# Cross attention with a feed-forward layer: the softmax product moved from GpSimd to VectorE

**Profiler page.** The page is one execution under the profiler, slowest core; times in us unless marked ns, Lnnn a source line. Parts: engine busy times, 40 slices in busy tenths (PEclk is TensorE's granted clock), DMA queues, the critical chain, the costliest instruction groups (busy, mean ns, idle before and its releaser), DMA issues.

```text
span 107.4 us, 1572 instructions; the slowest of 8 cores (105.9 to 107.4 us)
## 1 busy us (share of the span) xinstructions
PE 99.0 (92%) x512; PEld 73.6 (68%) x512; DVE 80.1 (75%) x134; ACT 70.2 (65%) x159; POOL 28.2 (26%) x28
## 2 busy tenths in 40 slices
PE   6988953999999999999999999999999999999980
PEld 6932412668658767776886769869687769879960
DVE  0057039785999999899999999899797974637521
ACT  5016415829779729999864999779999561466510
POOL 3040004000202571524614404372236504040000
PEclk9999999599999999999999999999999999999999
DMA  2898989999999999999999913994999970000002
GB/s 60 250 227 229 371 308 302 298 364 320 336 308 348 339 299 241 311 296 351 357 333 311 302 67 101 281 360 92 330 248 294 315 245 0 0 6 0 0 0 98
DMA packets 7047, 24.96 MB, mean 232 GB/s; under 512 B 1152, under 2 KB 1632, under 8 KB 4992
## 3 DMA queue, kind: packets, MB, share of 16 engines
q1 hardware_dynamic: 6848, 24.74, 73.7%
q0 software_dynamic: 48, 0.13, 0.6%
q10 hardware_dynamic: 144, 0.00, 0.1%
HBM read 24.60 MB, written 0.26 MB: 231 GB/s over the span
## 4 chain that ended last, share of the span: by engine, by line
PE 64%; DVE 18%; DMA 12%; issue 3%; ACT 1%; DVEq 0%; POOLq 0%
PE YB L644 20%; PE QB L644 17%; DVE wl L459 8%; DMA rope<-rope_table_d,idx 8%; PE SB L690 6%; DVE t L459 5%; DMA pos<-pos_d 4%; PE OB L713 4%; PE TQ L676 3%; PE OB L644 3%; PE OB L826 2%; PE QB L833 2%; PE TP L700 1%; DVE rot L459 1%; PE TQ L837 1%
## 5 line engine op out<-in xcount | busy, mean ns | idle before, releaser
L459 DVE TENSOR_TENSOR wl<-raw,wh 128x1024 fp32r<-128x1024 f32 (+1 forms) x39 | 42.3, 1119 | 0.1
L319 ACT ACTIVATE wh<-raw 128x1024 fp32r<-128x1024 f32 (+1 forms) x39 | 34.1, 923 | 5.9 <-DMA raw<-first_d 4.8
L286 POOL TENSOR_TENSOR probs<-probs,rinv 128x256 f32<-128x256 f32 x8 | 9.5, 1182 | 28.8 <-DVE rinv L559 27.0
L276 POOL TENSOR_TENSOR rot<-t 128x512 f32<-128x512 f32 x7 | 11.2, 1606 | 12.4 <-DVE t L459 12.4
L389 ACT ACTIVATE probs<-sm,rmax 128x64 f32<-128x64 f32 x32 | 10.7, 340 | 2.9 <-DVE rmax L554 2.9
L644 PE MATMUL YB<-wh,oh 128*128 128x512 f32 x28 | 12.1, 433 | 0.0
L644 PE MATMUL QB<-wh,xh 128*128 128x512 f32 x25 | 11.2, 447 | 0.2
L644 PE MATMUL YB<-wh,ol 128*128 128x512 f32 x28 | 11.1, 395 | 0.0
L644 PE MATMUL YB<-wl,oh 128*128 128x512 f32 x28 | 11.1, 395 | 0.0
L459 DVE TENSOR_TENSOR t<-QB,rope 128x512 f32<-128x512 f32 x16 | 10.2, 676 | 1.0 <-PE QB L644 1.0
L644 PE MATMUL QB<-wh,xl 128*128 128x512 f32 x25 | 9.9, 394 | 0.0
(11 more groups left out here) (123 smaller groups left out, 173.5 us busy)
## 6 DMA issues: line engine op xcount, KB each, us to landing
raw<-wo_d SPq DMA_DIRECT2D x8, 1024.0 KB, 9.4
raw<-wq_d SPq DMA_DIRECT2D x6, 1024.0 KB, 12.1
raw<-first_d SPq DMA_DIRECT2D x20, 256.0 KB, 9.2
v<-v_d SPq DMA_DIRECT2D x1, 1376.0 KB, 11.3
raw<-wv_d SPq DMA_DIRECT2D x1, 1024.0 KB, 15.2
u<-u_d SPq DMA_DIRECT2D x1, 640.0 KB, 11.1
cf<-ctxT_d SPq DMA_DIRECT2D x1, 256.0 KB, 4.5
x_rows<-x_d SPq DMA_DIRECT2D x1, 256.0 KB, 5.5
```

Of the source, the lines that this page charges most:

```text
L276: nc.gpsimd.tensor_tensor(rot[:, r % 2], t1[:, r % 2], t2[:, r % 2], ALU.add).then_inc(rot_ok, 1)
L286: nc.gpsimd.tensor_tensor(columns(g), columns(g), per_row(rinv, g), ALU.mult).then_inc(sm_ok, 1)
L319: return nc.scalar.activation(dst, src, ACT.Copy)
L459: return nc.vector.tensor_tensor(o, a, b, op)
```

**Timings so far.**

| | before |
|---|---|
| median of 3 runs (lowest to highest) | 108.91 us (108.18 to 109.5) |
| the profiled execution | 109.23 us, span of its slowest core 107.4 us |
| busy TensorE / weight loads | 99.0 us (92%) / 73.6 us |
| busy VectorE | 80.1 us (75%) |
| busy ScalarE | 70.2 us (65%) |
| busy GpSimd | 28.2 us (26%) |
| splitting, low parts (VectorE) | 39 pieces, 42.3 us, mean 1119 ns |
| softmax product (GpSimd) | 8, 9.5 us, mean 1182 ns |
| rotary additions (GpSimd) | 7, 11.2 us, mean 1606 ns |

**Reference program.**

```python
x = x + attention(layernorm(x), ctx)       # 32 heads of 128, 8 key/value heads, rotary q and k
#   scores = q k^T / sqrt(128); where(mask == 0) -1e9; softmax; probs @ v; @ Wo
x = x + ffn(layernorm(x))                  # ((x U1) V1 + b1), silu(gate) * up, U2, V2, + b2
```

**Modification.** The product of the exponentials with the inverse sums is made by VectorE right behind the reciprocal. GpSimd's loop keeps the rotary additions (and the sums of u1 in the last iteration). Query group 5 has 3 chunks split where it had 4, and the lists of the splitting and of the output chunks change; entry 0 of AFTER isn't read, as the loop starts at 1.

```diff
-SPLITS = [0, 0, 3, 3, 3, 4, 3, 4, 3, 4, 3, 4]
+SPLITS = [0, 0, 3, 3, 3, 4, 3, 4, 3, 3, 3, 4]
...
-HIGH_A = [0, 3, 2, 1, 0, 0, 0, 0]
-HIGH_B = [0, 0, 0, 0, 1, 0, 0, 1]
+HIGH_A = [0, 3, 2, 0, 0, 0, 0, 0]
+HIGH_B = [0, 0, 0, 1, 1, 0, 0, 1]
 HIGH_C = [0, 1, 2, 0, 0, 0, 0, 0]
-HIGH_D = [0, 2, 1, 3, 2, 4, 3, 0]
-LOW_A = [0, 2, 3, 2, 4, 1, 1, 1]
-LOW_B = [0, 0, 1, 2, 0, 1, 1, 1]
-LOW_C = [0, 1, 0, 0, 0, 1, 1, 2]
+HIGH_D = [0, 2, 2, 3, 2, 4, 2, 0]
+LOW_A = [0, 2, 3, 2, 4, 2, 2, 2]
+LOW_B = [0, 0, 1, 2, 0, 0, 0, 0]
+LOW_C = [0, 1, 0, 0, 0, 1, 0, 3]
...
-BEFORE = [0, 0, 2, 2, 1, 0, 2, 5]
-AFTER = [0, 0, 2, 1, 2, 3, 2, 2]
+BEFORE = [0, 0, 2, 2, 1, 0, 3, 3]
+AFTER = [2, 0, 2, 1, 3, 3, 1, 1]
...
-            def softmax(g):
-                pool.wait_ge(sm_inv, g + 1)
-                nc.gpsimd.tensor_tensor(columns(g), columns(g), per_row(rinv, g), ALU.mult).then_inc(sm_ok, 1)
...
-                softmax(s)
...
             def sums(g):
                 dve.wait_ge(sm_exp, g + 1)
                 nc.vector.reciprocal(rinv[:, g % 2], rsum[:, g % 2]).then_inc(sm_inv, 1)
+                dve.wait_ge(sm_inv, g + 1)
+                tt(columns(g), columns(g), per_row(rinv, g), ALU.mult).then_inc(sm_ok, 1)
```

More of the change, by code:

```diff
@@ L555, in mask_scores, with columns, per_row @@
                                      negate=True).then_inc(sm_max, 1)
+            def columns(g):
+                return probs[:, g % 2].rearrange("p (n k) -> p n k", k=S)
+            def per_row(v, g):
+                return v[:, g % 2].unsqueeze(2).to_broadcast([P, 2 * B, S])
             def sums(g):
```

**After the run.** New time over old: 1.0124, so slower.

Over 20 runs each the kernel before took 108.3 us (107.62 to 110.37) and the changed one 109.79 us (109.0 to 111.41): a ratio of 1.0124, 95% interval 1.0097 to 1.0152, so about 1.35 us slower (1.05 to 1.65). The ratio compares only the fast runs of each kernel, while the medians take in the slow ones too, so the two don't agree to the last digit.

The account below looks back on a forecast made before the run. The loop was taken as bound by TensorE, with VectorE nearly as full. The terms 0.45 + 0.4 + 0.15 - 0.5 gave +0.5 us, so 109.4 us, no change; range 107.7 to 110.7 us.

Parts of the forecast that it names:

- The first product stands directly before the rotary products, +0.45 us: At 28.26 us, on VectorE's part of the chain: the first product ahead of the rotary products adds 0.45 us.
- One more unsplit chunk costs TensorE 0.15 us: On TensorE: five matmuls with a raw pair took 1.55 us, three split ones half of 1.39; cost 0.15 us.
- Delays of 0.5 us per iteration leave stalls of 0.4 us in the middle: Mid-loop: rotary addition ends 0.25 us before its transposition, so delayed products stall TensorE about 0.4 us over two iterations.
- The narrower piece of query group 5: Splitting on VectorE, placed in the second half: a narrower piece gives back about 0.5 us more.
- In the second half the product is mostly absorbed: VectorE idles before its reciprocals (0.38 us in one row); further splitting goes ahead of them, so the product mostly disappears there.
- Some 0.5 us may be saved at the end of the loop: Loop end: shorter route from reciprocal to transposition and new order of output chunks may save some 0.5 us.

**Why the prediction came near in time and missed the outcome.**

The prediction put the kernel at 109.4 us, half a microsecond slower and within 1% of before; it took 109.79 us, by the ratio 1.24% (0.97 to 1.52%) slower than before. The time lay in its range, the likeliest outcome was missed. That the time came so near is partly luck. The prediction added its 0.5 us to 108.91 us, the median of three runs; over 20 runs before took 108.3 us, and the change cost 1.35 us and not 0.5. Among its terms, too, a stall that didn't come made up in part for a saving that didn't come.

The main cause of the measured loss is VectorE's work at two places of the chain. The first product stands ahead of the first rotary products of query group 1, before TensorE's part of the chain begins (0.47 us). The new lists bring the last transposition forward by 2.1 us, to where the product, made by VectorE, is only just ready, or late (0 to 0.74 us, by core; the same work of VectorE holds up GpSimd's row sums there). A chunk that is no longer split adds 0.17 us, and about 0.23 us lies outside of the span.

- *The first product stands directly before the rotary products, +0.45 us.* Right. The distance from the first rotary products to those of query group 1 grew from 11.89 to 12.36 us, and fell back to 11.89 with this one product put back on GpSimd.
- *One more unsplit chunk costs TensorE 0.15 us.* Right in size. From the scores of group 3 to those of group 4, between which the chunk stands, TensorE takes 7.36 us, where it took 7.20 on all cores but one, and in the chains of the slowest cores these scores start 7.37 and 7.20 us apart: 0.16 to 0.17 us for the chunk.
- *Delays of 0.5 us per iteration leave stalls of 0.4 us in the middle.* The wait is real, but not in this kernel. The narrower piece of query group 5, whose saving the prediction booked in the second half, stands between the product of group 2 and the rotary products that follow. There it takes 0.69 us in place of 1.22, more than the product's 0.43 adds. With that chunk split again, the first product put back and the row sums made early, TensorE waited for the rotary addition, and the way from the scores of group 3 to those of group 4 took 7.54 us: 0.34 us more than before, though the chunk was split as before. With the products moved and no list changed it took as long, VectorE set most of the loop, and cores at full clock were 1.44 us longer than before.
- *In the second half the product is mostly absorbed.* Right up to the last one. The idle times before the reciprocals are gone, and TensorE doesn't wait.
- *Some 0.5 us may be saved at the end of the loop.* This is the step that failed. Before, TensorE didn't wait for the last transposition on any core, so there was nothing to save. The transposition came 7.0 us after the start of the last group's scores, and GpSimd's product was done 5.9 to 6.8 us after it (cores 0, 1 and 5). The new order has 22 of 28 output chunks ahead of the transposition, where there were 24, and three fewer in the last iteration. So it is due 4.9 us after the scores, while two split pieces stand ahead of the last reciprocal in place of one, and VectorE's product is done after 4.8 us at best (core 2). The product gained less time than the transposition, and TensorE waited 0.57 us for it on core 5. The prediction named the order of the chunks but didn't set the two arrival times against each other. The shorter route is worth something only under the new lists: with these lists and the products left on GpSimd, the transposition came at least 5.11 us after the scores, 0.20 us later than with VectorE's product. But that kernel, too, lost 0.4 to 1.0 us in the loop, so the loss at the end comes with the order.
- What it didn't see at all: in that stretch GpSimd still adds up rows of u1, the first weight of the feed-forward layer, and the two engines hold each other up. The pair of split pieces took 2.35 us on core 2, where GpSimd had finished, and 3.12 us on core 5, where both ran. On cores 1 and 7 GpSimd's two additions took 1.70 to 1.79 and 1.31 to 1.32 us, where 0.74 and 0.45 were enough on core 2. There TensorE waited 0.32 and 0.33 us for the column sums that are made from them, ahead of the transposition. With the additions made early from other rows (which leaves out the right sums), the loop, from the mask of group 1 to VectorE's sum behind the last but one output group, took 50.21 to 50.28 us on all cores, where it had taken 50.22 to 50.98.
- Nor did it see a cost outside of the span, the time from the slowest core's first to last instruction. What the measured time has beyond it was 1.74 to 1.86 us in every run of a kernel with a product on GpSimd, and 1.97 to 2.09 us in every run of one without. Why is open.

The sum by core is 0.47 in front, 0.17 to 0.93 in the loop and -0.03 behind it, so 0.6 to 1.4 us; with the 0.23 us outside of the span it is 0.8 to 1.6. The time is that of the slowest core, and measured were 1.05 to 1.65 us. In the runs that the ratios use, those of before taken beside the experiments, the mean span of the slowest core rose from 106.72 to 107.62 us, by 0.90, and with the 0.23 outside that makes 1.13 us. How often the slowest core is one that also has the late row sums wasn't counted. The timed ratio with the first product put back (1.0169, 1.0082 to 1.0255) doesn't confirm that term.

The Trainium skill's page "SBUF — State Buffer" says in its section "SBUF: two separate sides" of VectorE and GpSimd: "The shared pair is an exclusive lock, not a bandwidth split"; of a VectorE operation with two SBUF inputs and a GpSimd one that reads SBUF, whichever starts first has it for the whole instruction. The traces agree: before, on core 0, GpSimd's product of 128x256 took 0.61 us at its shortest and 1.50 us at the median, and after, the addition of 128x128 took 0.45 us on core 2 and 1.32 us on core 5, as one split piece of 1.2 us stood in its way or not.

**What to carry to other kernels.**

When a product moves to an engine that has idle time in sum, place each of its instances: the one that stands on that engine's own stretch of the chain costs its whole length, one with a consumer far behind costs nothing, and a smaller neighbour ahead of the next hand-over can pay for it. Book a saving only where the trace shows a wait that it removes; here the last transposition had none. When the order of the filler work changes at the same time, set the new due time of every consumer against the new arrival of its operand, at the end of the loop above all, where there is nothing left to fill a wait. Look at what the third engine does in that stretch: work that is off the chain can still lengthen an instruction that is on it. And compare the measured time with the span as well: a part of a difference can lie outside of it.

**What the runs showed of the hardware beyond that.**

In each of the two profiled executions the slowest core was one whose TensorE ran at half clock for a while: on core 5 of before the granted clock was 0.65 and then 0.50 of full speed from 18 to 22 us, after TensorE had waited 2.74 us, and a matmul of 512 columns took 0.63 us for 0.40; on core 3 of after it was 0.58 and 0.56, after a wait of 1.98 us. Half is the 1.2 GHz level of its clock, full the 2.4 GHz one. From the first rotary products to those of query group 1 these two cores took 13.04 and 13.49 us, where the quickest took 11.89 and 12.36. Not all of that need be the clock: core 7 of before took 13.43 us with a mean clock of 0.998. It happens in both kernels: in the runs that the ratios use, 16 of 224 cores of before and 11 of 176 of after had a mean granted clock below 0.99, and the slowest core was such a one in 10 of 28 runs before and 7 of 22 after. Nothing here suggests that the change makes it more frequent.
